# Two-layer transformer on one core: the first attention's Q, K and V projections with fp16 parts in place of float32r parts

### What is the reference?

```python
h = _layernorm(x, axis=-1) * (1 + ca) + sa
q = jnp.einsum('bsd,hed->bhse', h, W_Q)      # 16 heads of 128, 2048 tokens, width 256
k = jnp.einsum('bsd,hed->bhse', h, W_K)
v = jnp.einsum('bsd,hed->bhse', h, W_V)
scores = jnp.einsum('bhse,bhme->bhsm', q, k) * scale     # causal
z = jnp.einsum('bhsm,bhme->bhse', jax.nn.softmax(scores, axis=-1), v)
x = x + ga * jnp.einsum('bhse,hde->bsd', z, W_O)
```

### Which lines change?

The input's parts and the weights' parts of Q, K and V become fp16. The weights are multiplied by 64 before the split: ScalarE does it inside its rounding pass, and GpSimd makes a scaled float32 copy with a pass of its own, from which it subtracts. The factor 1/64 is taken out where the projections are read from PSUM, in ScalarE's copy and in VectorE's subtraction, which becomes a fused multiply and subtract. The first weights are scaled in the same way in the norm phase. The number and sizes of the matmuls stay.

```diff
             pool.wait_ge(self.is_gated, len(self.gated))
+        for to, w, factor in self.scales:
+            self.nc.gpsimd.tensor_scalar(to, w, factor, None, ALU.mult).then_inc(self.is_scaled, 1)
+        if self.scales:
+            pool.wait_ge(self.is_scaled, len(self.scales))
         for hi, _, w in self.splits:
             self.nc.gpsimd.tensor_copy(hi, w).then_inc(self.hi_ready, 1)
         for n, (hi, lo, w) in enumerate(self.splits):
             pool.wait_ge(self.hi_ready, n + 1)
-            self.nc.gpsimd.tensor_tensor(lo, w, f32(hi), ALU.subtract)
+            self.nc.gpsimd.tensor_tensor(lo, w, leading(hi), ALU.subtract)

...
                 nc.vector.tensor_tensor(h_lo[:, k, b * QB:(b + 1) * QB], h32[:, n % 2],
-                                        f32(h_hi[:, k, b * QB:(b + 1) * QB]), ALU.subtract).then_inc(lo_ready, 1)
+                                        leading(h_hi[:, k, b * QB:(b + 1) * QB]), ALU.subtract).then_inc(lo_ready, 1)

...
         self.stage = [m.sb("stage_even", [P, 768]), m.sb("stage_odd", [P, 1280])]
-        self.qk_hi = [m.sb(f"wqk_hi{i}", [P, KC, 2, P], F32R) for i in range(2)]
-        self.qk_lo = [m.sb(f"wqk_lo{i}", [P, KC, 2, P], F32R) for i in range(2)]
-        self.v_hi, self.v_lo = m.sb("wv_hi", [P, KC, 2 * P], F32R), m.sb("wv_lo", [P, KC, 2 * P], F32R)
+        self.qk_hi = [m.sb(f"wqk_hi{i}", [P, KC, 2, P], F16) for i in range(2)]
+        self.qk_lo = [m.sb(f"wqk_lo{i}", [P, KC, 2, P], F16) for i in range(2)]
+        self.v_hi, self.v_lo = m.sb("wv_hi", [P, KC, 2 * P], F16), m.sb("wv_lo", [P, KC, 2 * P], F16)
+        self.scaled = m.sb("scaled", [P, 1024])

     def beside(self, w_odd):
         stage = self.stage[1]
         qk = [w[1][:].rearrange("p k c n -> p (k c n)") for w in (self.qk_hi, self.qk_lo)]
         v = [w[:].rearrange("p k n -> p (k n)") for w in (self.v_hi, self.v_lo)]
-        return Beside([(stage[:], w_odd[0])], splits=[(*qk, stage[:, 0:512]), (*v, stage[:, 512:1024])])
+        scaled = self.scaled
+        return Beside([(stage[:], w_odd[0])], scales=[(scaled[:], stage[:, 0:1024], W_SCALE)],
+                      splits=[(*qk, scaled[:, 0:512]), (*v, scaled[:, 512:1024])])

...
                     nc.gpsimd.tensor_tensor(wo_gated[:], w[:, -D:], gate64[:], ALU.mult).then_inc(gated, 1)
+                    wide = 1024 if parity else 512
+                    nc.gpsimd.tensor_scalar(scaled[:, 0:wide], w[:, 0:wide], W_SCALE, None, ALU.mult).then_inc(w_scaled, 1)
+                    pool.wait_ge(w_scaled, n + 1)
                     pool.wait_ge(w_hi_ready[parity], (2 + parity) * (i + j + 1 - parity))
-                    nc.gpsimd.tensor_tensor(wqk_lo[parity][:].rearrange("p k c n -> p (k c n)"), w[:, 0:512],
-                                            f32(wqk_hi[parity][:]).rearrange("p k c n -> p (k c n)"), ALU.subtract)
+                    nc.gpsimd.tensor_tensor(wqk_lo[parity][:].rearrange("p k c n -> p (k c n)"), scaled[:, 0:512],
+                                            wqk_hi[parity][:].rearrange("p k c n -> p (k c n)"), ALU.subtract)
                     if parity:
-                        nc.gpsimd.tensor_tensor(wv_lo[:].rearrange("p k n -> p (k n)"), w[:, 512:1024],
-                                                f32(wv_hi[:]).rearrange("p k n -> p (k n)"), ALU.subtract)
+                        nc.gpsimd.tensor_tensor(wv_lo[:].rearrange("p k n -> p (k n)"), scaled[:, 512:1024],
+                                                wv_hi[:].rearrange("p k n -> p (k n)"), ALU.subtract)
                     nc.gpsimd.tensor_tensor(wo_lo[parity][:], wo_gated[:], wo_hi[parity][:], ALU.subtract).then_inc(w_ready, 1)
...
                         act.wait_ge(aux_filled, place["V", 0, NT // 2 - 1] + 1)
-                    nc.scalar.activation(wqk_hi[parity][:].rearrange("p k c n -> p (k c n)"), w[:, 0:512], ACT.Copy).then_inc(w_hi_ready[parity], 1)
+                    nc.scalar.activation(wqk_hi[parity][:].rearrange("p k c n -> p (k c n)"), w[:, 0:512], ACT.Copy,
+                                         scale=W_SCALE).then_inc(w_hi_ready[parity], 1)
                     if parity:
-                        nc.scalar.activation(wv_hi[:].rearrange("p k n -> p (k n)"), w[:, 512:1024], ACT.Copy).then_inc(w_hi_ready[parity], 1)
+                        nc.scalar.activation(wv_hi[:].rearrange("p k n -> p (k n)"), w[:, 512:1024], ACT.Copy,
+                                             scale=W_SCALE).then_inc(w_hi_ready[parity], 1)
                     act.wait_ge(gated, at(place[s], "W") + 2)
...
                     out = (q_hi if which == "Q" else k_hi)[:, h % 2, b * QB:(b + 1) * QB]
-                    nc.scalar.activation(out, ps_aux[:, n % AB], ACT.Copy).then_inc(aux_hi, 1)
+                    nc.scalar.activation(out, ps_aux[:, n % AB], ACT.Copy, scale=1.0 / W_SCALE).then_inc(aux_hi, 1)
                 elif kind == "V":
                     n = place[s]
                     act.wait_ge(aux_filled, at(n, "AUX") + 1)
                     src = ps_aux[:, n % AB].rearrange("p (t h e) -> p t h e", t=2, h=2)
                     t = slice(2 * s[2], 2 * s[2] + 2)
-                    nc.scalar.activation(v_hi[EVEN][:, t, 0:P], src[:, :, 0], ACT.Copy)
+                    nc.scalar.activation(v_hi[EVEN][:, t, 0:P], src[:, :, 0], ACT.Copy, scale=1.0 / W_SCALE)
                     if s[2] == 0 and h >= 2:
                         act.wait_ge(v_copied, 2 * at(place["VCOPY", h - 1], "VC") + 2)
-                    nc.scalar.activation(v_hi[NEXT_ODD][:, t, 0:P], src[:, :, 1], ACT.Copy).then_inc(aux_hi, 1)
+                    nc.scalar.activation(v_hi[NEXT_ODD][:, t, 0:P], src[:, :, 1], ACT.Copy, scale=1.0 / W_SCALE).then_inc(aux_hi, 1)
                 elif kind == "EXP":
...
                     tok = slice(b * QB, (b + 1) * QB)
-                    nc.vector.tensor_tensor(lo[:, h % 2, tok], ps_aux[:, n % AB], hi[:, h % 2, tok], ALU.subtract).then_inc(aux_free, 1)
+                    nc.vector.scalar_tensor_tensor(lo[:, h % 2, tok], ps_aux[:, n % AB], 1.0 / W_SCALE, hi[:, h % 2, tok],
+                                                   ALU.mult, ALU.subtract).then_inc(aux_free, 1)
                 elif kind == "V":
                     n = place[s]
                     dve.wait_ge(aux_hi, at(hi_place[s], "HI") + 1)
                     src = ps_aux[:, n % AB].rearrange("p (t h e) -> p t h e", t=2, h=2)
                     t = slice(2 * s[2], 2 * s[2] + 2)
-                    nc.vector.tensor_tensor(v_lo[EVEN][:, t], src[:, :, 0], v_hi[EVEN][:, t, 0:P], ALU.subtract)
-                    nc.vector.tensor_tensor(v_lo[NEXT_ODD][:, t], src[:, :, 1], v_hi[NEXT_ODD][:, t, 0:P], ALU.subtract).then_inc(aux_free, 1)
+                    nc.vector.scalar_tensor_tensor(v_lo[EVEN][:, t], src[:, :, 0], 1.0 / W_SCALE, v_hi[EVEN][:, t, 0:P], ALU.mult, ALU.subtract)
+                    nc.vector.scalar_tensor_tensor(v_lo[NEXT_ODD][:, t], src[:, :, 1], 1.0 / W_SCALE, v_hi[NEXT_ODD][:, t, 0:P],
+                                                   ALU.mult, ALU.subtract).then_inc(aux_free, 1)
                 elif kind == "MAX":
...
             m = Memory(nc, layer, "h0")
-            h_hi = m.sb("h_hi", [P, KC, T], F32R)
-            h_lo = m.sb("h_lo", [P, KC, T], F32R)
+            h_hi = m.sb("h_hi", [P, KC, T], F16)
+            h_lo = m.sb("h_lo", [P, KC, T], F16)
             w = Attention0Weights(nc, layer)
```

More of the change, by code:

```diff
@@ L32, with leading @@
 LOWEST = -3e38
+W_SCALE = 64.0
 def f32(ap):
     return ap.bitcast(F32)
+def leading(ap):
+    return f32(ap) if ap.dtype == F32R else ap
 class Memory:
@@ L180, with __init__ @@
 class Beside:
-    def __init__(self, loads=(), gated=(), splits=()):
-        self.loads, self.gated, self.splits = loads, gated, splits
+    def __init__(self, loads=(), gated=(), splits=(), scales=()):
+        self.loads, self.gated, self.splits, self.scales = loads, gated, splits, scales
     def open(self, nc, m):
@@ L189, in open @@
         self.loaded, self.is_gated, self.hi_ready = m.sem("w_loaded"), m.sem("w_gated"), m.sem("w_hi_ready")
+        self.is_scaled = m.sem("w_scaled")
     def sync(self, sp):
@@ L421, in attention0_phase @@
         m = Memory(nc, ctx, "a0", reuse=True)
-        stage, wqk_hi, wqk_lo, wv_hi, wv_lo = w.stage, w.qk_hi, w.qk_lo, w.v_hi, w.v_lo
+        stage, wqk_hi, wqk_lo, wv_hi, wv_lo, scaled = w.stage, w.qk_hi, w.qk_lo, w.v_hi, w.v_lo, w.scaled
         wo_gated = m.sb("wo_gated", [P, D])
@@ L449, in attention0_phase @@
         w_loaded = [m.sem("w_loaded_even"), m.sem("w_loaded_odd")]
-        gated, w_ready = m.sem("gated"), m.sem("w_ready")
+        gated, w_ready, w_scaled = m.sem("gated"), m.sem("w_ready"), m.sem("w_scaled")
         w_hi_ready = [m.sem("w_hi_ready_even"), m.sem("w_hi_ready_odd")]
@@ L807 @@
 UNITS0 = NB * (SHARED0 + E0)
-W_SCALE = 64.0
 def ffn0_phase(nc, a, cw_dram, x, ident, shift_scale, gate_row, stats):
```

### Where does the old version spend its time?

The page is one execution under the profiler, slowest core; times in us unless marked ns, Lnnn a source line. Parts: engine busy times, 40 slices in busy tenths (PEclk is TensorE's granted clock), DMA queues, the critical chain, the costliest instruction groups (busy, mean ns, idle before and its releaser), DMA issues. The chain is left out here.

```text
span 2657.1 us, 51743 instructions
## 1 busy us (share of the span) xinstructions
PE 2472.9 (93%) x19976; PEld 1553.2 (58%) x19976; DVE 1901.5 (72%) x3690; ACT 1481.2 (56%) x2662; POOL 1000.0 (38%) x987
## 2 busy tenths in 40 slices
PE   6899999999999999999996999779999997999999
PEld 5577777777777777777763444452232224566665
DVE  5778867778677786777867666547899974855544
ACT  3466666666666666666774443323567775543332
POOL 1255545555455554555564666500011003410000
PEclk7899999999999999999998999875999998999999
DMA  3000000000000000000004446330000001522121
GB/s 111 1 11 7 11 8 1 11 7 11 7 2 11 8 11 7 7 6 7 11 2 159 131 126 130 71 111 1 1 25 25 1 2 43 161 86 65 60 72 49
DMA packets 51834, 105.05 MB, mean 40 GB/s; under 512 B 9288, under 2 KB 13512, under 8 KB 51592
## 3 DMA queue, kind: packets, MB, share of 16 engines
q1 hardware_dynamic: 50376, 100.96, 12.8%
q0 software_dynamic: 1216, 0.79, 0.1%
HBM read 94.84 MB, written 6.68 MB: 38 GB/s over the span
## 5 line engine op out<-in xcount | busy, mean ns | idle before, releaser
L542 POOL TENSOR_TENSOR a_p_lo<-a_p,a_p_hi 128x512 f16<-128x512 f32 (+3 forms) x640 | 650.5, 1022 | 629.9 <-ACT a_p_hi L696 626.5
L771 DVE TENSOR_TENSOR a_s<-a_ps_s,a_neg_rows 128x512 f32<-128x512 f32 (+3 forms) x640 | 386.9, 605 | 129.8 <-PE a_ps_s L616 80.5
L695 ACT ACTIVATE a_p<-a_s 128x512 f32<-128x512 f32 (+3 forms) x640 | 360.3, 563 | 210.9 <-DVE a_s L771 209.8
L629 PE MATMUL a_ps_z<-a_v_hi,a_p_hi 128*128 128x129 f16 x2176 | 398.6, 221 | 3.4 <-DVE a_zn L781 3.4
L631 PE MATMUL a_ps_z<-a_v_hi,a_p_lo 128*128 128x129 f16 x2176 | 397.3, 220 | 0.0
L630 PE MATMUL a_ps_z<-a_v_lo,a_p_hi 128*128 128x128 f16 x2176 | 396.7, 219 | 0.0
L1851 DVE TENSOR_REDUCE a_partial<-a_ps_m 128x1 f32<-128x512 f32 (+3 forms) x640 | 346.3, 603 | 43.1 <-PE a_ps_m L1775 20.6
L745 DVE TENSOR_REDUCE a_partial<-a_ps_aux 128x1 f32<-128x512 f32 (+3 forms) x640 | 361.1, 601 | 0.0
L1832 ACT ACTIVATE a_p<-a_ps_s 128x1024 f32<-128x1024 f32 (+3 forms) x320 | 268.0, 896 | 164.8 <-PE a_ps_s L1802 164.3
L696 ACT ACTIVATE a_p_hi<-a_s 128x512 f16<-128x512 f32 (+3 forms) x640 | 354.3, 554 | 0.0
L629 PEld LDWEIGHTS a_ps_z<-a_v_hi,a_p_hi 128*128 128x128 f16 x2176 | 212.5, 98 | 51.0 <-issue 17.5
(11 more groups left out here) (345 smaller groups left out, 5543.0 us busy)
## 6 DMA issues: line engine op xcount, KB each, us to landing
f_cw<-cw SPq DMA_DIRECT2D x160, 256.0 KB, 4.0
w_stage<-in_f_chunks SPq DMA_DIRECT2D x25, 384.0 KB, 3.2
wa_stage_odd<-in_w_odd SPq DMA_DIRECT2D x10, 640.0 KB, 3.8
f_experts<-in_f_experts SPq DMA_DIRECT2D x8, 512.0 KB, 9.3
f_cw<-cw SPq DMA_DIRECT2D x16, 224.0 KB, 3.1
wa_stage_even<-in_w_even SPq DMA_DIRECT2D x9, 384.0 KB, 2.9
set_wmod<-in_wmod SPq DMA_DIRECT2D x2, 1536.0 KB, 9.0
f_cw<-cw SPq DMA_DIRECT2D x16, 192.0 KB, 2.8
```

Source lines behind the costliest of these rows:

```text
L542: nc.gpsimd.tensor_tensor(p_lo[:, u % PR, c:QB], p32[:, u % EB, c:QB], p_hi[:, u % PR, c:QB], ALU.subtract).then_inc(p_lo_ready, 1)
L629: nc.tensor.matmul(z[:, 0:P + 1], p_hi[:, u % PR, q], v_hi[v][:, kt, 0:P + 1], start=(kt == 0 and t % 2 == 0), stop=False)
L695: nc.scalar.activation(p32[:, u % EB, c:QB], s32[:, u % SR, c:QB], ACT.Exp, scale=scale)
L771: nc.vector.tensor_tensor(s32[:, u % SR, c:QB], ps_s[:, u % SB, c:QB], neg_rows[:, h % 2, qb * QB + c:(qb + 1) * QB], ALU.add).then_inc(s_ ...
```

### How long did it take before?

| | |
|---|---|
| time, median of 3 runs | 2661.25 us (2659.09 to 2665.94) |
| profiled execution: time / span | 2658.89 us / 2657.1 us |
| busy over the span: TensorE / weight loads / VectorE / ScalarE / GpSimd | 93% / 58% / 72% / 56% / 38% |
| first attention | about 47 to 1400 us |
| TensorE busy in each 80 us of 110 to 1310 us | 77.5 to 78.9 us, granted clock 1.00 |
| TensorE waits for VectorE's row maximum (L745), 40 to 1400 us | 21.2 us, 45 times |
| Q/K projections (L566) / V projections (L575) | 768 matmuls of 512 columns / 768 of 256 columns |
| weight load of a float32r projection / of an fp16 matmul | 188 to 192 ns / 98 ns |
| VectorE, Q or K remainder (L730) / a fused 128x512 pass (L757) | 690 ns / 682 ns |
| GpSimd in SPLIT of a head with V, one instance | 1288.04 to 1292.39 us, then four LO steps without a pause |
| GpSimd, scaling of 128x256 float32 (L516) | 0.85 us |

### What was expected?

TensorE was taken to set the time. About 16.5 us from closer projection matmuls, perhaps 1 or 2 us from weight loads, less 1 to 4 us lost to VectorE, gave 2,647 us, range 2,640 to 2,657.

### Did it help?

New time over old: 0.9912, so faster.

The changed kernel takes 2640.13 us (median of 5 runs, 2631.14 to 2644.28) against 2663.46 us before (5 runs, among them the three of the table): ratio 0.9912, 95% interval 0.9895 to 0.9929, 23.3 us less. The profiled execution took 2642.68 us.

The account below looks back on a forecast made before the run.

Parts of the forecast that it names:

- TensorE is the limit and the gain passes to the end: Windows from 110 to 1310 us: TensorE busy 77.5 to 78.9 of every 80 us, so savings on its chain shorten the kernel.
- Distance of two projection matmuls, 12 ns less for Q and K, 10 ns less for V, 16.5 us in all: Q, K and V projections: 768 matmuls of each kind start closer together in fp16, about 16.5 us saved.
- Only 1 or 2 us more where a projection follows a 128-column matmul: Weight loads shrink 190 to 98 ns but hide behind matmuls; only behind 128-column matmuls may another 1 or 2 us show.
- VectorE takes back 1 to 4 us: Row maxima: TensorE waits 21 us there for VectorE, which gets no faster; 1 to 4 us of the gain lost.
- GpSimd's pass is covered by 3.5 us of slack: Each head: scaling pass of at most 1.7 or 3.4 us mostly fits, remainders being ready some 3.5 us before use.
- the wait that was priced: Probabilities' remainders held back by GpSimd: TensorE stops 2 us or more in each of 16 heads, 2,675 us; slower: chance 0.04.

### Why was the prediction right, and which terms were mis-sized?

The main cause: TensorE sets the pace of the first attention, and it works off the same 1,536 projection matmuls faster with fp16 operands. With the types changed and none of the scaling work the kernel took 2634.68 us, 0.9891 of before; with the scaling work and the float32r types it took 2670.57 us, 1.0034 of before.

The forecast was 2,647 us, some 14 less than the 2661.25 on its table, in a range of 2,640 to 2,657. The measured 2640.13 lies 0.13 us inside that range, which is less than the runs scatter: the path was right, but that the median fell inside the range is luck, because the sum was too small in two of its terms.

- *TensorE is the limit and the gain passes to the end: right.* The 12 heads from head 2 to head 14 went from 992.6 to 973.6 us, and the whole kernel gained 23.3 us.
- *Distance of two projection matmuls, 12 ns less for Q and K, 10 ns less for V, 16.5 us in all: right in kind, a little small.* Inside a run of projections it was 231 to 216 ns and 119 to 109. The 227 ns of the forecast were read in head 0; in the later heads float32r takes 231 on average. Why is not shown: the work of the other engines is not the reason, for the 36 of these matmuls beside which none of VectorE, ScalarE and GpSimd worked also take 231. With 15 and 10 ns the sum of 768 each is 19 us.
- *Only 1 or 2 us more where a projection follows a 128-column matmul: mis-sized; this is the step that failed.* There the first float32r matmul took 286 ns (Q, K) and 183 (V), against 216 and 115 in fp16: 5.0 us in 12 heads, 6.7 by proportion in 16. When the 128-column mask matmul was put second in its unit instead of last, so that most projections stood behind a wider score matmul, the float32r kernel won 2.5 us in the 12 heads and the fp16 kernel nothing. The forecast saw the loads shrink from 190 to 98 ns but took them for hidden nearly everywhere, and its rows show projections behind projections only; behind a matmul whose turn is 56 ns a load of 190 ns is not hidden. That it is the load which is late is read from the traces: the second projection matmul starts 0.15 us (Q, K) or 0.04 us (V) after the end of the first one's load, behind 128 columns and behind 256 alike. No run changed the load's length without the type. The Trainium skill, "TensorE: Matmul & The Clock Gate", section "Weight-path perf modes", says that the fast weight load is on for 128 weights when the type is not FP32. It does not name float32r; in this trace fp16 loads take 98 ns and float32r loads 188 to 192, so here float32r is on the slow side, which fits the rule if it counts as FP32.
- *VectorE takes back 1 to 4 us: about the right size, the wrong reason.* TensorE's time at the row maxima grew 2.3 us in the 12 heads. It did not come from VectorE staying as slow as it was: with fp16 types and no added work those 12 heads took 971.3 us and the time at the maxima was 110.7 us, against 110.5 before. The time was lost to GpSimd's added pass, as the next point shows.
- *GpSimd's pass is covered by 3.5 us of slack: right for the wait that was priced, and another one was missed.* TensorE did not stop for the probabilities' remainders; between 110 and 1310 us the tightest of them was ready 1.25 us before its use. But the pass (1.49 us for 512 columns, 2.77 for 1024) pushed GpSimd's queue under VectorE's remainder of Z, which took 1.28 us in place of 0.68 in every second head. The kernel with the heads' pass left out and all else kept (its weights' remainders lack the factor 64) took 971.0 us for the 12 heads, 2.5 less than with it, and that remainder of Z was back at 0.68. The norm phase paid too: four of VectorE's normalizations took 3.33 us where they had taken 1.37, and the first projection stood 16.5 us behind the first transposition instead of 15.0 (15.1 with the types alone).

### To carry to other kernels

Read what a matmul costs at two places: inside a run of its kind, over many heads and not the first alone, and as the first behind a short matmul; the distance in one run hides the second. Where TensorE sets the pace, fp16 in place of float32r paid here by 6 to 8% of each projection matmul and by shorter weight loads behind short neighbours. An order that puts wider matmuls ahead of the slow loads got half of that second gain with float32r kept (2.5 of 5.0 us). A pass added to an idle GpSimd is to be priced also by what VectorE does at the moment to which it pushes GpSimd's later work.

### What did the runs show of the hardware that was not expected?

- VectorE's subtraction of two SBUF operands, 128x512 to fp16 (the remainder of Z), takes 0.97 to 1.69 us when a GpSimd subtraction is already running at its start (all 144 such cases in the 12 heads of the seven profiles), and 0.68 us otherwise (192 cases, even where a GpSimd subtraction starts during it). The maxima that VectorE reads from PSUM keep their 0.68 in either case. The Trainium skill, "SBUF — State Buffer", section "Who interferes with whom", says that a VectorE instruction with two SBUF inputs contends with a GpSimd instruction that reads SBUF, and that tensor_reduce never does; these rows agree.
- A float32r matmul of 512 columns stood 0.227 us behind its neighbour in head 0 and 0.231 on average later, whether the other engines worked or not; fp16 stood at 0.216 in both.
- A float32r weight load of 188 to 192 ns is covered by a 512-column matmul ahead and not by a 128-column one: the first projection matmul then takes 286 ns instead of 231. fp16's 98 ns load costs nothing in either place.
